# Attention and mixture of experts in one launch: the exp of each round split by head, and narrower waits in the layer norm stage

### What is the reference?

```python
q, k, v = heads(x @ Wq.T), heads(x @ Wk.T), heads(x @ Wv.T)
attn = softmax(einsum('nhqd,nhkd->nhqk', q, k) / sqrt(64), axis=3)
x = layernorm(x + merge(einsum('nhql,nhld->nhqd', attn, v)))
probs = softmax(x @ router_w + router_b)
gate = top-6 of probs, divided by their sum, zero elsewhere
out = 0
for e in range(16):
    out = out + x @ expert_w[e] * gate[:, e:e+1]
x = layernorm(x + out / max(sum(gate), EPS) + EPS * sum(top_p))
```

### What does the change do?

The scores of the two heads are signalled one by one, and the exp becomes two instructions of 128x1024, one per head, each with a count of its own; the scores of head 0 wait only for the first half of the exp before. In the layer norm stage the load of a token tile and the transposes wait for the vector work that last read their buffers (of two tiles earlier, or of the end of the experts' products) rather than for nearly all vector work before them.

```diff
-                    t.wait_ge(sE, exp_need)
                     for head in range(2):
+                        t.wait_ge(sE, max(0, exp_need - 1 + head))
                         rows = slice(head * 64, (head + 1) * 64)
                         for qc in range(2):
                             ins = t.matmul(
...
                                 start=True, stop=True, tile_position=(head * 64, 0))
+                        if head == 0:
+                            ins.then_inc(tS, 1)
                     ins.then_inc(tS, 1)
                 q("tensor", ftS)
-                ctS.v += 1
+                ctS.v += 2
                 s_done = ctS.v
...
-                    sc.wait_ge(tS, s_done)
                     if pv_need > 0:
                         sc.wait_ge(tV, pv_need)
-                    sc.activation(pbuf(kc % 2), PS[:, 0:2048], AF.Exp,
+                    P = pbuf(kc % 2)
+                    sc.wait_ge(tS, s_done - 1)
+                    sc.activation(P[:, 0:1024], PS[:, 0:1024], AF.Exp,
+                                  bias=cb3[:, :], scale=0.125).then_inc(sE, 1)
+                    sc.wait_ge(tS, s_done)
+                    sc.activation(P[:, 1024:2048], PS[:, 1024:2048], AF.Exp,
                                   bias=cb3[:, :], scale=0.125).then_inc(sE, 1)
                 q("scalar", fse)
-                csE.v += 1
+                csE.v += 2
...
-            ve_need = cvE.v - 1 if t_i >= 2 else 0
+            if blk > 0 and tt < 2:
+                ve_need = ffn_end_ve[blk - 1]
+            elif t_i >= 2:
+                ve_need = fvu_counts[t_i - 2]
+            else:
+                ve_need = 0
```

More of the change, by code:

```diff
@@ L390, in build @@
     cvE.v += 1
+    fvu_counts = {}
+    ffn_end_ve = {}
     for blk in range(NBLK):
@@ L456, in build @@
             cvE.v += 1
+            fvu_counts[t_i] = cvE.v
             u_done = cvE.v
@@ L631, in build @@
                 cvE.v += 1
+        ffn_end_ve[blk] = cvE.v
         for tt in range(BT):
```

### Where does the old version spend its time?

One profiled execution on the slowest core, in us unless ns is written; L12 is line 12 of the kernel. 1 busy time (PEld: TensorE's weight loads), 2 busy tenths in 40 slices (PEclk: granted clock), 3 DMA queues, 4 the chain that ended last, 5 costly groups with the idle time before them and its releaser, 6 DMA issues.

```text
span 3223.5 us, 30313 instructions; the slowest of 8 cores (3215.1 to 3223.5 us)
## 1 busy us (share of the span) xinstructions
PE 2086.2 (65%) x11925; PEld 855.2 (27%) x12032; DVE 770.3 (24%) x1587; ACT 1028.0 (32%) x609; POOL 51.5 (2%) x64
## 2 busy tenths in 40 slices
PE   6786855555555555555555552299999413999993
PEld 2332311111111111111111111144444111444441
DVE  2332200000000000000000006633333666333336
ACT  0000266666666666666666661000000000000000
POOL 1000000000000000000000000000000000000000
PEclk9998999999999999999999995599999755999996
DMA  6565200000000000000000003034444013444441
GB/s 84 73 79 80 40 1 1 1 1 1 1 1 0 1 1 1 1 1 1 1 1 1 0 1 66 27 52 79 79 79 79 39 46 72 71 73 76 72 76 52
DMA packets 63111, 113.24 MB, mean 35 GB/s; under 512 B 2496, under 2 KB 23008, under 8 KB 62976
## 3 DMA queue, kind: packets, MB, share of 16 engines
q0 software_dynamic: 58368, 94.53, 19.5%
q1 hardware_dynamic: 4608, 16.78, 1.4%
HBM read 197.32 MB, written 8.39 MB: 64 GB/s over the span
## 4 chain that ended last, share of the span: by engine, by line
PE 48%; ACT 32%; DVE 9%; issue 6%; DMA 3%; DVEq 1%; ACTq 1%; POOL 0%; SPq 0%; POOLq 0%
ACT s_RC L339 31%; PE s_PS L605 27%; PE s_PS L282 10%; PE s_PS L218 5%; PE s_PS L239 3%; DMA s_RC<-xfm 2%; DVE s_RC L434 1%; PE s_PS L363 1%; DMA s_RC<-xqf 1%; DVE s_RC L642 1%; DVE s_QO L492 1%; DVE s_RC L646 1%; DVE s_RC L441 1%; DVE s_QO L353 1%; DVE s_RC L355 1%
## 5 line engine op out<-in xcount | busy, mean ns | idle before, releaser
L339 ACT ACTIVATE s_RC<-s_PS,s_cb 128x2048 bf16<-128x2048 f32 x512 | 1007.3, 1967 | 565.2 <-PE s_PS L282 565.2
L605 PE MATMUL s_PS<-s_RB,s_QO 128*128 128x512 bf16 x4014 | 882.2, 380 | 14.8 <-DVE s_gates L560 10.6
L282 PE MATMUL s_PS<-s_QO,s_RA 64*128 64x512 bf16 x2048 | 331.1, 397 | 635.5 <-ACT s_RC L339 634.3
L605 PEld LDWEIGHTS s_PS<-s_RB,s_QO 128*128 128x128 bf16 x4096 | 401.4, 98 | 494.9 <-issue 13.8
L353 DVE CAST s_QO<-s_PS 128x1024 bf16<-128x1024 f32 x16 | 19.6, 1225 | 1491.7 <-PE s_PS L312 1491.7
L300 PE MATMUL s_PS<-s_RC,s_RB 128*64 128x512 bf16 x2048 | 329.2, 400 | 20.7 <-ACT s_RC L339 20.7
L666 ACT ACTIVATE s_tE<-s_tB 128x1 f32<-128x1 f32 x16 | 3.2, 203 | 991.1 <-DVE s_tB L658 991.1
L312 PE MATMUL s_PS<-s_RC,s_ozb 128*64 128x512 bf16 x2048 | 316.6, 388 | 0.0
L282 PEld LDWEIGHTS s_PS<-s_QO,s_RA 64*128 64x128 bf16 x2048 | 75.2, 94 | 878.4 <-issue 878.4
L623 DVE SCALAR_TENSOR_TENSOR s_RB<-s_PS,s_gates,s_RA 128x1024 f32<-128x1024 f32 x128 | 164.3, 1284 | 278.4 <-PE s_PS L605 278.4
L218 PE MATMUL s_PS<-s_RC 128*128 128x512 bf16 x753 | 170.6, 387 | 57.4 <-DMA s_RC<-xfm 31.3
(11 more groups left out here) (74 smaller groups left out, 530.5 us busy)
## 6 DMA issues: line engine op xcount, KB each, us to landing
s_RB<-ew POOLq DMA_DIRECT2D x32, 2048.0 KB, 16.2
s_RC<-xfm POOLq DMA_DIRECT2D x16, 1024.0 KB, 12.4
s_RC<-xtm SPq DMA_DIRECT2D x16, 512.0 KB, 3.5
y<-s_RC SPq DMA_DIRECT2D x16, 512.0 KB, 2.6
s_RC<-xqf POOLq DMA_DIRECT2D x4, 1024.0 KB, 16.7
s_RC<-wkT POOLq DMA_DIRECT2D x1, 2048.0 KB, 18.0
s_RC<-wvT POOLq DMA_DIRECT2D x1, 2048.0 KB, 17.8
s_RC<-wqT POOLq DMA_DIRECT2D x1, 2048.0 KB, 18.4
```

Of the source, the lines that this page charges most:

```text
L282: ins = t.matmul(PS[:, head * 1024 + qc * 512: head * 1024 + (qc + 1) * 512], RA[rows, c * SQ + kc * 128: c * SQ + (kc + 1) * 128], QO[row ...
L339: sc.activation(pbuf(kc % 2), PS[:, 0:2048], AF.Exp, bias=cb3[:, :], scale=0.125).then_inc(sE, 1)
L605: ins = t.matmul(PS[:, pb + jh * 512: pb + (jh + 1) * 512], QO[:, dc * TOK + t_i * 128: dc * TOK + (t_i + 1) * 128], wbuf(par)[:, dc * 102 ...
```

### What were the times without the change?

| what | value |
|---|---|
| time, median of 3 runs | 3315.69 us (3222.91 to 3349.56) |
| profiled execution, its own time | 3225.02 us |
| its span | 3223.5 us (cores 3215.1 to 3223.5) |
| TensorE busy | 2086.2 us (65%) |
| VectorE busy | 770.3 us (24%) |
| ScalarE busy | 1028.0 us (32%) |
| exp of the scores (L339), 512 of them | 1007.3 us busy, mean 1967 ns, 565.2 us of waiting for L282 before them |
| share of the chain that ended last | PE 48%, ACT 32% (L339 31%), DVE 9% |
| mean granted TensorE clock | 0.909 |

### Did it help?

Change in run time: -9.6%.

| what | before | after |
|---|---|---|
| median of 10 runs (lowest to highest) | 3225.11 us (3222.56 to 3349.56) | 2916.93 us (2913.61 to 3005.71) |
| ratio to before, 95% interval | | 0.9037 (0.9018 to 0.9056) |
| profiled execution | 3225.02 us | 2916.61 us |
| its span | 3223.5 us | 2915.1 us |
| mean granted TensorE clock of the slowest core | 0.909 | 0.900 |

In some executions of every kernel here the cores of one die (four of the eight) or of both show a lower granted clock and the time is some per cent longer; the ratios and, from here on, the times of the experiments leave such executions out, which are also why the first three runs of before had a median of 3315.69 us. The kernel became 9.6% faster, by 308 us.

The account below looks back on a forecast made before the run. The prediction had ScalarE (2.29 us) and TensorE's chain (about 2.2) nearly level, so a 2.35 us attention round: 266 us less over 512 rounds, plus 3 us in layer norm, from 3,223 to about 2,955 us, between 2,880 and 3,080.

Parts of the forecast that it names:

- The sum: Whole kernel: 512 x (2.87 - 2.35) = 266 us less in attention and 3 us in layer norm, from 3,223 us.
- The mechanism: Attention: scores of one head run beneath the exp of the other, removing ScalarE's wait of 0.91 us a round.
- The price of the split: Attention, ScalarE: one more instruction a round, 1.97 + 0.20 us and two gaps of 0.06 us, a round of 2.29 us.
- the friction between them: Attention: ScalarE and TensorE are near the same period, 2.29 and about 2.2 us, so the round was taken as 2.35 us.
- ScalarE's part: Attention: ScalarE's two exp halves with their gaps were put at 2.29 us a round.
- TensorE's part: Attention: two handovers of 0.14 us, 0.43 for each head's scores, 1.05 for products and sums: about 2.2 us a round.
- The layer norm stage: Layer norm stage: the new waits buy almost nothing, as VectorE, in order, sets its pace; put at 3 us.
- The way to a slower kernel that the prediction named: Attention: denser rounds held at TensorE's lower clock, 4.1 us a round, about 3,850 us; chance of any slower result 0.02.

### Why was the prediction right, and where its sizes were off?

The forecast was 2,955 us within 2,880 to 3,080; the kernel took 2916.93 us, 308 us less than before. The sum had 269: 266 in attention and 3 in the layer norm stage.

**The mechanism was right: the start of one head's scores beneath the exp of the other is the main cause of the gain.** Before, ScalarE waited 0.91 us in each of 512 rounds of 2.87 us. With the exp split and signalled by head, but the scores of head 0 still waiting for the whole exp, it waited 0.83 us in a round of 2.95 us and the kernel took 3,259 us. With that one wait moved to the first half of the exp, the wait was 0.34 us in every second round, a round took 2.24 us, and the kernel 2,917 us. The split alone, with all waits as before, made the kernel 1.5% slower (3268.78 against 3221.15 us).

**The price of the split was sized too high.** The prediction took 0.20 us for a further instruction and two gaps of 0.06 us, for 2.29 us of ScalarE a round. Measured were 2.02 us where the halves follow each other without a wait, and 2.12 with the split alone, where they stand between waits: a half takes 1.11 us, but the next one starts 1.00 to 1.02 us after it, since instructions that follow each other overlap by 0.1 us instead of leaving a gap. The Trainium skill (ScalarE: Activation LUTs, What ACT_TABLE_LOAD costs) gives about 280 ns + 0.833 ns per column for such an instruction with a pointer as bias, and an overlap of about 93 ns for neighbours. The traces agree nearly: 1,967 ns for 2,048 columns, where an estimate from these figures of the page is 1,986, 1,109 to 1,116 ns for 1,024, where it is 1,133, and about 100 ns of overlap.

**What sets the round now was named only in part.** The prediction put ScalarE at 2.29 us, TensorE's chain at about 2.2, and took 2.35 for the friction between them. The measured mean is 2.24, with neither engine full: in 4.47 us, two rounds, each waits once for the other (0.34 and 0.35 us). That 2.24 came out so near to 2.35 is partly luck: ScalarE's part was 0.27 us too high, and the chain over both engines, which adds to it, was not worked out. TensorE's part was nearly right, and for a reason worth seeing: the scores of one head alone hold TensorE for 0.48 to 0.52 us (the prediction took 0.43), almost as long as those of both heads side by side did before (0.54). So the change costs TensorE about half a microsecond a round, 1.59 to 2.06 us, and wins because that runs beneath the exp. The chain that fits is second half of the exp (1.11), handing over (0.14), scores of head 1, products and sums (1.51), scores of head 0 of the next round until the exp starts (0.70), first half until the second starts (1.01): 4.47 us. This is read from the trace of the changed kernel and was not confirmed by experiment: leaving out two matmuls of twelve took no time out of that chain (1.50 us against 1.51), and another order of TensorE's work brought a lower clock with it.

**The sum.** 512 x (2.35 - 2.24) = 56 us more gain than forecast. Against that, the ends of the passes, which the prediction left out: a pass of before is 98.7 us, or 6.9 us over 32 rounds of 2.87; one of after is 79.6 us, or 7.9 to 8.1 over 32 rounds of 2.24; about 1.1 us x 16 = 18 us given back. 266 + 56 - 18 = 304, and the passes show 305. The last 3 us of the 308 lie ahead of attention, where nothing was changed.

**The layer norm stage was right to be counted as almost nothing.** The prediction gave 3 us. From the end of the last pass to the end of the kernel it is 1276.9 us before and 1276.7 us after, and with the old waits there and only attention changed the kernel took 2916.31 us. VectorE goes through its list in order, and hardly waited for the token loads in either kernel: 5.5 us in all before, 5.1 after.

**The way to a slower kernel that the prediction named exists, but this change doesn't take it, and it was priced too high for this kernel.** It was: denser rounds might be held at TensorE's lower clock, with all 1.9 us of matmuls doubled to 3.8, 4.1 us a round and 3,850 us. In the changed kernel the granted clock over attention is 0.94 (0.95 before). In the microseconds in which it does stand at 0.50 a round took 2.82 us, not 4.1, because the scores of the two heads then run side by side again (0.96 us for both). Held there for all 512 rounds the kernel would come out near the time before, by an estimate from 2.82 against 2.87 us a round; no run was held there. With another order of the same matmuls (the scores of head 0 between the products and the sums, and a third exp buffer, which alone left the time at 2912.70 us) the clock stood at 0.50 to 0.52 through attention, the scores of the heads ran apart, a round took 3.92 us and the kernel 3709.83 us.

### What carries over to other kernels?

Where two engines take turns on one buffer, look for a part of the buffer that is free before the whole is: splitting the instruction costs little (here two halves took 2.02 us in a row without waits and 2.12 between waits, against 1.97 for the whole), but the gain comes only from the wait that the split lets you move, so move that wait and measure with it. Count what the split takes from the other engine as well: two pairs of matmuls that ran side by side in 0.54 us took about 0.5 us each once a wait stood between them. Estimate the new round as a chain over both engines, since both can idle while neither is full. After every change in the order of TensorE's work read its granted clock by stage: the same matmuls in another order took 27% longer here (3709.83 against 2916.93 us).

### What did the hardware show that was not expected?

TensorE can be busy for all of the time and yet stay at the lower level of its clock. With the scores of head 0 put between the products and the sums it stood at 0.50, that is 1.2 GHz, with TensorE busy for 14.00 us of the 14.00 from 370 to 384 us. After the last scores of a pass only products and sums ran, from 488.80 us on, and the clock rose (0.93 from 492 to 493 us); it fell again when the next pass began. In the changed kernel the clock also falls where a pass ends, and comes back. Windows of the kernel after, around the end of a pass (the column before the last two is the granted clock):

```profile
1000.00:1002.00 2.00, 0.00 (x0) 0.00 (x0) 2.00 (x2) 0.00 (x0) 0.00 (x0) 0.97 0.00 0
1002.00:1004.00 2.00, 1.63 (x8) 1.57 (x8) 0.23 (x1) 0.00 (x0) 0.00 (x0) 0.50 0.00 0
...
1008.00:1010.00 2.00, 2.00 (x13) 0.62 (x12) 0.00 (x0) 1.51 (x2) 0.00 (x0) 0.68 0.00 0
1010.00:1012.00 2.00, 2.00 (x12) 0.55 (x8) 0.00 (x0) 1.36 (x2) 0.00 (x0) 0.50 0.00 0
1012.00:1016.00 4.00, 3.73 (x22) 0.99 (x20) 0.00 (x0) 3.74 (x4) 0.00 (x0) 0.98 0.00 0
```

It was idle for over 2 us, then at 0.50, and back at 0.98 from 1012 us on; while the clock is low ScalarE waits again (1.36 us busy of 2.00). The kernel before has such stretches too:

```profile
1070.00:1072.00 2.00, 2.00 (x10) 0.55 (x8) 0.00 (x0) 1.63 (x1) 0.00 (x0) 0.50 0.00 0
```

So how much of the 1.1 us more that the end of a pass costs now is due to the clock stays open. The Trainium skill (TensorE: Matmul & The Clock Gate, What's actually happening) says that the low clock is the state at rest and that activity releases it. The pass ends of the changed kernel agree; the altered order, at 0.50 with busy time of 14.00 us in 14.00, does not, if activity is read as busy time. TensorE was busy for 2.00 of 2.00 us in the changed kernel too just before its clock came back, so busy time alone does not tell the two apart. What in the order makes the difference no run here shows.

The matmuls of the two heads that write to different 64 columns of the array run side by side so fully that leaving out two of twelve in a round changed nothing: 2914.18 us against 2916.93. The scores of the two heads, on different 64 rows, do so as well, but only where no wait stands between them: before the change the next group of matmuls starts 0.54 us after the four of both heads, and after it 0.48 to 0.52 us after the two of one head.
